# First layer of a two-layer attention and expert kernel: q's norm ahead of k's second projection, norm 1 a quad later, value products of two quads in a row

## What was changed

Three things change in the order of the first layer. In PROJECTED sq, aq, nq, uq, hq and lq (q) move ahead, kB moves from place (4, 2) to (5, 3), and sk and ak move back by half a quad or more; nk and all behind it stay. In FINISHED the norms N10, N11, R2, N20 and N21 move back by three quarters of a quad to a quad. In batches 0 to 6 TensorE computes the value products of quads 0 and 1 at one place, then those of 2 and 3, and so on: the even quad a quad later than before, the odd one where it was.

```diff
 PROJECTED = (
-    dict(qA=(0, 2), qB=(1, 3), kA=(3, 0), kB=(4, 2), sq=(3, 3), aq=(4, 3), nq=(5, 3), sk=(6, 1),
-         uq=(7, 1), ak=(7, 2), hq=(7, 2), lq=(8, 0), nk=(8, 3), uk=(9, 3), hk=(10, 0), lk=(10, 2),
+    dict(qA=(0, 2), qB=(1, 3), kA=(3, 0), sq=(3, 1), aq=(3, 3), nq=(4, 2), kB=(5, 3), uq=(6, 1),
+         hq=(6, 2), lq=(7, 0), sk=(7, 0), ak=(7, 3), nk=(8, 3), uk=(9, 3), hk=(10, 0), lk=(10, 2),
          V0=(12, 0), V1=(14, 0)),
...
 FINISHED = (
     dict(BT3=(1, 2), DV3=(1, 3), PT1=(2, 1), RB=(2, 3), WO0=(7, 0), WO1=(10, 0), R1=(10, 3),
-         N10=(11, 1), N11=(12, 1), R2=(13, 1), N20=(14, 0), N21=(14, 2)),
+         N10=(12, 1), N11=(13, 0), R2=(14, 0), N20=(14, 3), N21=(15, 1)),
...
         def pv_quad(n, q):
 
-            projected, attended, finished = batches(n)
-            if q < 2:
-                return [] if finished is None else [(finished, QUADS - 2 + q)]
-            return [] if attended is None else [(attended, q - 2)]
+            _, attended, finished = batches(n)
+            b, at = (finished, QUADS - 2 + q) if q < 2 else (attended, q - 2)
+            if b is None:
+                return []
+            if b < LAST_A:
+                return [(b, at - 1), (b, at)] if at % 2 else []
+            return [(b, at)]
```

## What the kernel has to compute

```python
q, k, v = split(x @ Wqkv)                       # 16 heads of 16 channels
q, k = apply_rope(q), apply_rope(k)
q = q / sqrt(sum(q * q, per head) + 1e-6)
k = k / sqrt(sum(k * k, per head) + 1e-6)
out = softmax(q @ k.T / sqrt(16)) @ v           # per head, 512 x 512
x = layernorm(x + out @ Wo + bo)                # norm 1
# second layer, which starts with another layernorm (norm 2):
# x = x + msa(layernorm(x)); x = x + moe(layernorm(x)); x = layernorm(x)
```

## Baseline

| | |
|---|---|
| median of 3 runs | 1321.78 us (1318.96 to 1325.94) |
| profiled execution | 1318.96 us, span 1317.2 us |
| TensorE busy | 1210.1 us, 92% of the span |
| ScalarE busy | 881.5 us, 67% |
| VectorE busy | 844.1 us, 64% |
| GpSimd busy | 275.7 us, 21% |
| mean granted TensorE clock | 0.978 of full speed |
| TensorE busy in 320 to 380 us | 59.33 of 60.00 us, granted clock 1.00 |
| ScalarE busy in 320 to 380 us | 47.83 of 60.00 us |

### Its profile

How to read it: one execution, slowest core, us unless ns; L and a number is a source line. 1 busy time by engine, 2 the same in 40 slices (tenths; PEclk the granted TensorE clock), 3 DMA queues, 4 the chain that set the end, 5 groups by cost and what they waited for, 6 DMA issues and landing times. The chain is left out here.

```text
span 1317.2 us, 19863 instructions
## 1 busy us (share of the span) xinstructions
PE 1210.1 (92%) x6662; PEld 618.6 (47%) x6662; DVE 844.1 (64%) x1944; ACT 881.5 (67%) x1570; POOL 275.7 (21%) x210
## 2 busy tenths in 40 slices
PE   4699999899999998999999999999785999999996
PEld 2233333233333332343434343434233899999995
DVE  5256577376564778888878788888773544444442
ACT  1488778678777666676766666766562567777775
POOL 3113222213211010121222222222121122221211
PEclk8799999899999999999999999999897999999998
DMA  5264242241344031214131313121749122112110
GB/s 167 71 163 106 92 147 87 86 145 61 116 144 144 17 112 51 87 42 109 40 113 50 113 49 113 50 88 59 230 147 277 40 72 57 57 50 61 53 50 5
DMA packets 102235, 122.54 MB, mean 93 GB/s; under 512 B 8882, under 2 KB 87986, under 8 KB 102131
## 3 DMA queue, kind: packets, MB, share of 16 engines
q1 hardware_dynamic: 79302, 89.12, 21.8%
q10 hardware_dynamic: 18400, 19.27, 4.9%
q0 software_dynamic: 4432, 12.87, 3.3%
HBM read 46.89 MB, written 24.27 MB: 54 GB/s over the span
## 5 line engine op out<-in xcount | busy, mean ns | idle before, releaser
L740 ACT ACTIVATE w_space<-bank 128x512 f32<-128x512 f32 x1024 | 552.1, 601 | 245.1 <-PE bank L510 232.3
L943 DVE TENSOR_REDUCE negm<-bank 128x1 f32<-128x512 f32 x512 | 329.4, 681 | 85.7 <-PE bank L545 85.1
L510 PE MATMUL bank<-w_space 96*128 96x512 bf16 (+1 forms) x1024 | 325.6, 383 | 38.0 <-DMA w_space<-work_space 14.2
L530 PE MATMUL bank<-w_space 128*32 128x512 f32 x2048 | 275.1, 609 | 3.1 <-DVE w_space L1099 3.1
L545 PE MATMUL bank<-w_space 96*128 96x512 bf16 x512 | 197.6, 386 | 12.9 <-DVE negm L943 11.1
L510 PEld LDWEIGHTS bank<-w_space 96*128 96x128 bf16 (+1 forms) x1024 | 91.5, 99 | 236.1 <-ACT w_space L740 139.6
L695 PE MATMUL bank<-w_space,work_space 128*128 x624 | 141.0, 379 | 0.0
L545 PEld LDWEIGHTS bank<-w_space 96*128 96x128 bf16 x512 | 49.6, 97 | 190.0 <-DVE negm L943 137.0
L576 PE MATMUL bank<-work_space,wqkv_sb 128*128 128x512 f32 x256 | 124.7, 612 | 7.3 <-DMA wqkv_sb<-in_w_qkv_dram 6.2
L1388 POOL TENSOR_TENSOR work_space<-w_space,work_space 128x1024 bf16<-128x1024 f32 x32 | 69.0, 2156 | 270.7 <-ACT work_space L783 161.8
L695 PEld LDWEIGHTS bank<-w_space,work_space 128*128 128x128 f32 x624 | 115.6, 190 | 14.1
(11 more groups left out here) (155 smaller groups left out, 1282.7 us busy)
## 6 DMA issues: line engine op xcount, KB each, us to landing
w_space<-work_space SPq DMA_DIRECT2D x372, 128.0 KB
w_space<-in_w_dram SPq DMA_DIRECT2D x14, 1024.0 KB, 15.1
work_space<-rows_dram SPq DMA_DIRECT2D x39, 256.5 KB, 2.6
work_space<-in_x_t_dram ACTq DMA_DIRECT2D x8, 512.0 KB, 3.6
work_space<-in_x_dram ACTq DMA_DIRECT2D x8, 512.0 KB, 4.6
x_dram<-xo SPq DMA_DIRECT2D x16, 256.0 KB, 4.6
h_dram<-row_sb SPq DMA_DIRECT2D x16, 256.0 KB, 3.9
work_space<-h_dram ACTq DMA_DIRECT2D x8, 512.0 KB, 3.9
```

Of the source, the lines that this page charges most:

```text
L510: nc.tensor.matmul(bank[:, :], k_stack[0:rows, b % 2, HEADS_AT_ONCE * g + j, kt * P:(kt + 1) * P], q_stack[0:rows, b % 2, HEADS_AT_ONCE * ...
L530: last = nc.tensor.matmul(pv_bank[VW * j:VW * (j + 1), :], v_aug[:, 1 - b % 2, at:at + VW], probs[:, q % PROBS, j, :], start=(kt == 0), st ...
L740: nc.scalar.activation(probs[:, q % PROBS, j, :], st_bank(b, c)[0][:, :], ACT.Exp, scale=SCALE).then_inc(exps, 1)
L943: ve.tensor_reduce(negm[:, c // TT, c % TT:c % TT + 1], mx_ring.bank(b, (g, c))[:, :], axis=AX.X, op=ALU.max, negate=True).then_inc(mx_rin ...
```

## Measured

Change in run time: +3.1%.

| | before | changed |
|---|---|---|
| median | 1322.12 us (1318.96 to 1325.94) | 1362.69 us (1361.49 to 1366.07) |
| ratio, 95% interval | 1 | 1.031 (1.0276 to 1.0343) |
| span of the profiled execution | 1317.2 us | 1364.3 us |
| mean granted TensorE clock | 0.978 | 0.962 |

A forecast was written before the change was run, and what follows sets the result against it. TensorE was taken to bound the first layer. Value pairs -12, norm 1 -2.5, q's chain +8 and k's chain +2 summed to about -4.5 us, so 1317 us, range 1306 to 1328.

The forecast's parts named there:

- That TensorE is the bound and only stalls and savings on it count: First layer: TensorE's rows follow almost without a gap while ScalarE idles, so only shortening or stalling TensorE's sequence counts.
- What a pair of value quads saves: TensorE, batches 0 to 6: each pair saves one switch in and one out, 0.22 us; 56 pairs, 12 us.
- its way to the slower side: Eight scores over four banks outrun ScalarE: 0.5 us waits in half the pairs, 1.6 at nq; 1331 us; slower: 0.25.
- The wait at q's head sum: TensorE at nq waits about 1.6 us for q's shortened chain; 11 us over seven batches, taken as 8.
- The wait at k's head sum: k's chain, with kB five chunks later, may cost 0.3 us a batch, 2 us in all.
- Norm 1 later: Norm 1 behind V0 on VectorE lets V1's bank drain sooner, saving TensorE 2 to 3 us.

## Looking back

### Why the prediction was wrong

The forecast was a small gain, 1317 us in a range of 1306 to 1328; the kernel took 1362.69 us, 3.1% more than before. The main cause: with the new order TensorE, which sets the pace of the first layer, waits for the head sums of q and k in every full stage (the work of one batch, 48.3 us undisturbed), 1.37 us at q's and 2.38 us at k's, and its clock falls to half behind each of the longer waits. Taking these two waits away, by putting q's scaling and split behind k's sum and q's square one chunk earlier, with the rest of the change left in, brought 1362.7 down to 1323.0 us.

- **That TensorE is the bound and only stalls and savings on it count: right.** ScalarE, VectorE and GpSimd were busy for about as long after as before (881.5 us of ScalarE in both); TensorE idled 26.5 us more and was busy 20.6 us more, the latter mostly because matmuls at half the clock last longer.

- **What a pair of value quads saves: right in size at the pair, wrong in the sum.** A pair was worked out to save 0.13 us by one switch out and 0.09 us by one switch in. It occupies TensorE for 1.86 us instead of 2.00. But of the 12 us over 56 pairs only about 3 came: with the pairs alone the kernel took 1319.5 us (ratio 0.9976, 0.9956 to 0.9996), and an undisturbed stage stayed at 48.34 us, so that where the 3 us arose is not shown. Up to eight scores now follow each other over four banks, so TensorE waits for ScalarE to read: six scores took 1.79 us where six pitches are 1.32, and over a stage the scores took 1.17 us more and the value products 1.11 us less. The forecast had this as its way to the slower side, but as a thing that either happens or not; with the pairs alone it is a cost that eats the gain and no more. (That way's terms, 14 us in half of the pairs and 3 more at q's head sum, add up to about 1334 us, where the forecast says 1331.)

- **The wait at q's head sum: right in mechanism, its cost too small.** The chain pair, score, exponential, square, sum was put at about 1.6 us of waiting; it is 1.37 us. The cost was then cut from 11 to 8 us, because ScalarE would hold back scores anyway. It did (the five scores ahead of the head sum lasted 1.47 us, where 1.26 is their time without a hold), but the time is lost all the same: with the square one chunk earlier, so that it runs during the pair, the wait was gone, a stage went from 49.20 to 47.38 us, more than the whole wait, and the kernel from 1340.0 to 1323.0 us, 17 us for the 8 of the forecast.

- **The wait at k's head sum: the step that failed.** It was put at 0.3 us a stage and is 2.38. The forecast looked at where kB, k's second projection product, stands on TensorE and not at what stands ahead of k's sum in VectorE's own order. The change moves q's scaling and split ahead of that sum; k's squares were ready at 187.75 us and their sum began at 190.71. Those steps also became slower where they were put, 2.36 us for two multiplications and 1.83 us for two casts, for 1.29 and 0.76 behind the sum, since there they ran beside GpSimd's rotation of k. These 2.14 us are most of the wait. An estimate from the rows: at the usual speed the sum would have begun 2.14 us earlier, still 0.8 us after the squares, and TensorE would have waited about 0.2 us, near the 0.3 of the forecast. So by the rows it is the queue together with this slowdown that made the wait; no run parts the two. With q's scaling and split behind the sum again the wait was gone and the kernel took 1340.0 us. So this one step was worth 22.7 us, the slow clock behind the wait included, more than half of the loss; the forecast had 2 us for it.

- **The clock: put at nothing, without a reason.** Behind the 2.38 us of waiting the granted clock is 0.50 (1.2 GHz of 2.4) for over 3 us, and the value pair in it takes 3.48 us. From k's head sum to the next product of the output projection it is 3.90 us at full clock (kernel without the wait) and 5.61 to 6.85 us in the changed kernel; summed over five stages, with two falls behind q's head sum, 14.2 us. The Trainium skill (TensorE: Matmul & The Clock Gate, Part 1: The HAM clock gate) says that the clock has these two levels and is set by how busy the engine has been of late; the trace agrees, with 1.00 before the wait and 0.50 behind it.

- **The fill: left out.** Batch 0 is projected with no scores beside it, and all of it goes through one dependency chain: with q's head sum ahead of kB, kB waits until q's chain is through. k's head sum began at 31.03 us instead of 22.65 and the first score at 50.40 instead of 43.19, 7.2 us later. With both waits cured (first score at 52.16), batch 0 in the old order (43.84) took the kernel from 1323.0 to 1317.9 us.

- **Norm 1 later: right in mechanism, below what can be measured.** TensorE's wait for the bank of v's second projection product, 2.3 us in all, went; with the norms alone moved the kernel took 1322.9 us, a ratio of 1.0001 (0.9978 to 1.0023).

How the parts add up. The spans of the profiled executions differ by 47.1 us (the medians by 40.6). Five full stages of them, from q's rotation of batch 2 to that of batch 7, took 250.5 us before and 275.2 after, 24.7 more. In them are 20.4 us of waits at the head sums (four of 1.37 and one of 3.04 at q's, five of 2.38 at k's), 14.2 us of slow clock and 1.6 us of waits for a bank ahead of k's head sum (five of 0.31). Off this go 7.3 us, by which one stage before was long for a stop of TensorE of 4.78 us and a slow clock behind it, and 4.8 us, five times the 0.96 us by which an undisturbed stage is shorter once both waits are cured (47.38 for 48.34): 24.1 us. Of the rest, 7.2 us are the later first score, 6.6 us the stage of batch 1, with such waits and a slow clock, 4.5 us the stretch from q's rotation of batch 7 to the second layer's first maximum, and 4.1 us in all stay open.

The order alone cost 1.44%, the pairs alone gained 0.24% and the norms gave nothing; together it is 3.1%. By the traces, what the sum of the single parts lacks comes from the order and the pairs meeting; no run has these two without the norms. The pairs make the order's waits longer: 0.48 us becomes 1.37 at q's head sum, since the exponential ahead of the square now stands behind two value quads, and 2.00 becomes 2.38 at k's, and the clock falls behind all six of the latter for four of six.

### What to carry to other kernels

When a step is moved in a software pipeline, list for every engine what now stands ahead of the step that the bounding engine waits for: here the longer wait came from the order on VectorE and not from where k's second projection stands on TensorE. Look also at which steps now run beside GpSimd, since they can take twice as long there. Price a wait on a dense TensorE with the slow clock that may follow it, and price the fill stage by itself, since nothing covers a chain there. And a saving in switches is worth only what the neighbouring queue (here four banks and ScalarE's 0.53 to 0.6 us) can follow.

### What the runs showed of the hardware

- A wait of 1.37 us at q's head sum was followed by the half clock in one of the six stages of the changed kernel that had it (the head sum took 1.72 us at 339.37, and 1.10 us at 176.06); one of 2.38 us was followed by it in all six stages that had it, one of 2.00 us (the new order alone) in four of six. A fall cost 1.63 to 2.95 us in the changed kernel.
- VectorE's float32 multiplication of 128x512 from two tiles takes 0.68 us, and up to 1.77 us while a GpSimd operation on float32 tiles runs; two casts of that size go from 0.76 to 1.83 us; GpSimd's own goes from 1.27 to 1.60 and 1.72 us beside it. With VectorE's steps moved away both were back at 0.68 and 1.27 us. The Trainium skill (GPSIMD Engine Reference, Specifications) says that the two engines share their interfaces to the on-chip memory and that VectorE's instructions with two inputs there contend; the trace agrees with its 1.77 for 0.68 us.
- TensorE stood still once for 4.78 us in the kernel before, with no semaphore to wait for, and for 1.0 to 3.6 us at other places in some of the others. The profile calls it issue; what it is stays open.
